# Two transformer layers: expert results scattered into token order for the second attention, and a first attention that opens with tokens, with the keys' ones written by transfers

### Which function is being tuned?

```python
# layer 0
h = layernorm(x) * (1 + ca) + sa
latent = (h @ W_k + h @ W_v) @ W_down_kv
k, v = latent @ W_up_k, latent @ W_up_v          # 16 heads of 8
scores = q @ k.T / sqrt(d) * exp(-0.01 * abs(i - j))
x = x + ga * (softmax(scores) @ v) @ W_o
h = layernorm(x) * (1 + cb) + sb
top_p, top_i = top_k(softmax(router(h)), 2)       # 8 experts
expert_out = gelu(h @ w1[e] + b1[e]) @ w2[e] + b2[e]
x = x + gb * sum_k(top_p[k] * expert_out[top_i[k]])
# layer 1
x = x + ga * window_attention(modulated layernorm(x))   # windows of 32, 16 heads of 8
x = x + gb * glu_expert_of_top1(modulated layernorm(x)) # 8 experts
```

### What does the change do?

First attention: the first sequence is loaded ahead of the constants and its statistics come first on VectorE; the memsets into the keys' stacks are replaced by four transfers from a tile of ones; the other memsets come after the first statistics. Rows of `xs` grow from 128 to 132 elements and carry the number of a row in the new `yd`, one number for each of the token's two choices, so the modulated tokens are written twice. The places are no longer stored. First experts: each tile's results are scattered by two indirect transfers into `yd`, in token order; padding rows carry a number out of bounds and are skipped. Second attention: the arithmetic on places and the gathers are gone, two plain loads a sequence take their place, the first sequence is loaded ahead of the constants, and the second is mixed before the maxima of the first.

```diff
-        h2 = [sb(f"ro_h{i}", [P, NC, D]) for i in range(2)]
+
+        h2 = [[sb(f"ro_h{i}{k}", [P, NC, NARROW]) for k in range(2)] for i in range(2)]
...
+                sp.dma_start(xin[0][:], x[0].rearrange("(c p) d -> p c d", p=P)).then_inc(x_in[0], 16)
+                sp.dma_start(mcol[0][:], cols[0]).then_inc(x_in[0], 16)
...
-                    sp.dma_start(place_out[b], place2[b % 2][:]).then_inc(place_done[b % 2], 16)
...
-                load_x(0)
                 load_x(1)
-                for dst, src in ((triu[:], k_prefix), (wr[:], w_router), (iota[:], k_iota[0:1, :].to_broadcast([P, NE])),
+                for dst, src in ((triu[:], k_prefix), (token[:], k_token), (wr[:], w_router), (iota[:], k_iota[0:1, :].to_broadcast([P, NE])),
                                  (base[:], k_base.unsqueeze(0).to_broadcast([P, NE])),
                                  (rbias[:, 0:NE], router_b.unsqueeze(0).to_broadcast([P, NE])),
                                  (rbias[:, NE:], lang_b.unsqueeze(0).to_broadcast([P, 4]))):
                     sp.dma_start(dst, src).then_inc(route_in, 16)
-                sp.wait_ge(cleared, 9)
+
+                sp.wait_ge(unit, 1)
+                for par in range(2):
+                    for a in range(2):
+                        sp.dma_start(stack_k[par][HALF * a + KMAX:HALF * a + KEXP].rearrange("p s i (n k) -> p (s i n) k", k=P),
+                                     ones16[0:KEXP - KMAX, :].unsqueeze(1).to_broadcast([KEXP - KMAX, 2 * NH // 2 * NC, P]))\
+                            .then_inc(ones, 16)
                 store_parts(0, 0)
                 store_parts(0, 1)
...
-                pe.wait_ge(cleared, 9)
-                pe.wait_ge(turned, 4)
-                pe.wait_ge(route_in, 16 * 6)
-                pe.wait_ge(blank, 1)
+                pe.wait_ge(turned, 3)
                 for name, p in first_uses():
                     does[name](p)
+                pe.wait_ge(cleared, 5)
+                pe.wait_ge(blank, 1)
+                pe.wait_ge(route_in, 16 * 7)
+                pe.wait_ge(turned, 4)
+                pe.wait_ge(ones, 64)
                 pe.wait_ge(stack_in[0][0], 16 * 4)
...
-                act.wait_ge(route_in, 16 * 6)
-                nc.scalar.activation(triu16[:], triu[:], ACT.Copy).then_inc(turned, 1)
...
+                act.wait_ge(route_in, 16 * 7)
+                nc.scalar.activation(triu16[:], triu[:], ACT.Copy).then_inc(turned, 1)
...
-                for par in range(2):
-                    nc.vector.memset(vx[par][:, :, :, HD:HD + 1], 1.0).then_inc(cleared, 1)
-                    nc.vector.memset(vx[par][:, :, :, HD + 1:], 0.0).then_inc(cleared, 1)
-                    for a in range(2):
-                        nc.vector.memset(stack_k[par][HALF * a + 32:HALF * a + HALF], 1.0).then_inc(cleared, 1)
+                nc.vector.memset(ones16[:], 1.0).then_inc(unit, 1)
                 nc.vector.memset(half[:], -0.5)
-                nc.vector.memset(pot[:], 0.0).then_inc(cleared, 1)
-                nc.vector.memset(lang[:, :, 4:5], 0.0)
-                nc.vector.memset(both[:, NC], 0.0)
-                nc.vector.memset(ones16[:], 1.0)
-                nc.vector.memset(zero[:], 0.0).then_inc(blank, 1)
-                dve.wait_ge(const_in, 160)
+
+                def clear():
+                    for par in range(2):
+                        nc.vector.memset(vx[par][:, :, :, HD:HD + 1], 1.0).then_inc(cleared, 1)
+                        nc.vector.memset(vx[par][:, :, :, HD + 1:], 0.0).then_inc(cleared, 1)
+                    nc.vector.memset(pot[:], 0.0).then_inc(cleared, 1)
+                    nc.vector.memset(lang[:, :, 4:5], 0.0)
+                    nc.vector.memset(both[:, NC], 0.0)
+                    nc.vector.memset(zero[:, :, 0:D], 0.0)
+                    for rows_of_two in h2:
+                        for k in range(2):
+                            nc.vector.memset(rows_of_two[k][:, :, D:].bitcast(U32), NOBODY)
+                    nc.vector.memset(zero[:, :, D:].bitcast(U32), NOBODY).then_inc(blank, 1)
...
-                        nc.vector.tensor_copy(at[:, 1], idxf[:])
                         for k in range(2):
-                            last = nc.vector.tensor_reduce(at[:, 0, :, k], picked[:, k], AX.X, ALU.add)
+                            nc.vector.tensor_scalar(h2[b % 2][k][:, :, D].bitcast(U32), token[:], float((k * NB + b) * S), None,
+                                                    ALU.add)
+                        for k in range(2):
+                            last = nc.vector.tensor_reduce(place2[:, :, k], picked[:, k], AX.X, ALU.add)
                         last.then_inc(ranked, 1)
...
-                dve.wait_ge(route_in, 16 * 6)
-                nc.vector.tensor_copy(first[:], base[:]).then_inc(based, 1)
                 for p in range(2):
                     statistics(p)
                     shift(p)
+                    if p == 0:
+                        clear()
                     decay(p, 0)
                     decay(p, 1)
+                dve.wait_ge(route_in, 16 * 7)
+                nc.vector.tensor_copy(first[:], base[:]).then_inc(based, 1)
...
-                    nc.gpsimd.tensor_tensor(h2[b % 2][:], xn2[:], mod2[:, 1].unsqueeze(1).to_broadcast([P, NC, D]),
+                    nc.gpsimd.tensor_tensor(xn2[:], xn2[:], mod2[:, 1].unsqueeze(1).to_broadcast([P, NC, D]),
                                             ALU.mult).then_inc(scaled2, 1)
                     pool.wait_ge(scaled2, b + 1)
-                    nc.gpsimd.tensor_tensor(h2[b % 2][:], h2[b % 2][:], mod2[:, 0].unsqueeze(1).to_broadcast([P, NC, D]),
-                                            ALU.add).then_inc(h2_ready, 1)
+                    for k in range(2):
+                        nc.gpsimd.tensor_tensor(h2[b % 2][k][:, :, 0:D], xn2[:], mod2[:, 0].unsqueeze(1).to_broadcast([P, NC, D]),
+                                                ALU.add).then_inc((h2_ready, twin_ready)[k], 1)
 
                 def scatter(b, c):
                     pool.wait_ge(placed, b + 1)
+                    pool.wait_ge(twin_ready, b + 1)
                     for k in range(2):
                         nc.gpsimd.indirect_dma_start(
                             out=xs[:, :], out_offset=bass.IndirectOffsetOnAxis(ap=pos2[b % 2][:, c, k:k + 1], axis=0),
-                            in_=h2[b % 2][:, c, :], in_offset=None).then_inc(scattered[b % 2], 16)
-
-                pool.wait_ge(cleared, 9)
+                            in_=h2[b % 2][k][:, c, :], in_offset=None).then_inc(scattered[b % 2], 16)
...
-        xt = [sb(f"xt{i}", [P, 2, WIDE if glu else D]) for i in range(DEEP)]
+        xt = [sb(f"xt{i}", [P, 2, WIDE if glu else NARROW]) for i in range(DEEP)]
...
-                        if glu:
-                            sp.wait_ge(stored[t % 4], 32 * ((t - DEEP) // 4 + 1))
+                        sp.wait_ge(stored[t % 4], 32 * ((t - DEEP) // 4 + 1))
                     sp.dma_start(xt[k][:], xs[bass.ds(row, TILE), :].rearrange("(p c) d -> p c d", c=2)).then_inc(x_in[k], 16)
                     sp.dma_start(wall[k][:], pack[ex]).then_inc(w_in[k], 16)
...
-                    if not glu:
-                        pool.dma_start(ys[t * TILE:(t + 1) * TILE, :].rearrange("(p c) d -> p c d", c=2), ysb[t % 4][:])\
-                            .then_inc(stored[t % 4], 16)
-                        continue
 
                     for c in range(2):
                         nc.gpsimd.indirect_dma_start(
                             out=ys[:, :], out_offset=bass.IndirectOffsetOnAxis(
-                                ap=xt[t % DEEP][:, c, 3 * D:3 * D + 1].bitcast(mybir.dt.uint32), axis=0),
-                            in_=ysb[t % 4][:, c, :], in_offset=None, bounds_check=NB * S - 1, oob_is_err=False)\
+                                ap=xt[t % DEEP][:, c, number:number + 1].bitcast(mybir.dt.uint32), axis=0),
+                            in_=ysb[t % 4][:, c, :], in_offset=None, bounds_check=top * NB * S - 1, oob_is_err=False)\
                             .then_inc(stored[t % 4], 16)
...
+                    for k in range(2):
+                        sp.dma_start(y[p % 2][:, :, k, :], yd[(k * NB + p) * S:(k * NB + p + 1) * S, :].rearrange("(c p) d -> p c d", p=P))\
+                            .then_inc(gathered[p % 2], 16)
                     sp.dma_start(mgate[p % 2][:], mix_gates[p].unsqueeze(0).to_broadcast([P, D])).then_inc(side_in[p % 2], 16)
...
+                load(0)
+                for dst, src in ((ident[:], k_ident), (head[:], k_head), (band[:], k_band), (edge[:], k_edge),
+                                 (tile[:], k_tile), (pick[:], k_pick), (sumw[:], k_sum), (wqkv[:], w_qkv),
+                                 (wout[:], w_out)):
+                    sp.dma_start(dst, src).then_inc(const_in, 16)
+
```

(93 more changed lines are left out.)

35 lines of the change are left out of this document (10 added, 25 removed).

### What did one profiled run look like?

The page is one execution under the profiler, slowest core; times in us unless marked ns, Lnnn a source line. Parts: engine busy times, 40 slices in busy tenths (PEclk is TensorE's granted clock), DMA queues, the critical chain, the costliest instruction groups (busy, mean ns, idle before and its releaser), DMA issues. The chain is left out here.

```text
span 2433.5 us, 56041 instructions
## 1 busy us (share of the span) xinstructions
PE 1972.2 (81%) x20256; PEld 1212.8 (50%) x20256; DVE 1523.7 (63%) x5288; ACT 1186.0 (49%) x2431; POOL 1093.6 (45%) x1020
## 2 busy tenths in 40 slices
PE   1498889888888888888872999925898889928997
PEld 0133333333333333333332999923676777727997
DVE  4477787788787888788742211233676667645665
ACT  0156665666665666666651444413455454413332
POOL 0544465665565565555433111125356565342333
PEclk6589997999998999899995999965887777859999
DMA  2334233334233333233113777622123322138772
GB/s 56 122 128 133 89 120 106 104 106 130 91 120 109 102 123 112 91 116 111 47 34 117 255 228 233 208 62 83 46 63 74 73 78 70 47 131 305 246 253 94
DMA packets 200237, 293.13 MB, mean 120 GB/s; under 512 B 46044, under 2 KB 161157, under 8 KB 193692
## 3 DMA queue, kind: packets, MB, share of 16 engines
q1 hardware_dynamic: 181660, 246.38, 32.8%
q0 software_dynamic: 18304, 43.16, 5.1%
HBM read 189.31 MB, written 99.09 MB: 119 GB/s over the span
## 5 line engine op out<-in xcount | busy, mean ns | idle before, releaser
L915 DVE CUSTOM_DVE_ANT_0 sd<-pmax,late 128x512 f32<-128x512 f32 x1024 | 675.2, 682 | 159.5 <-PE pmax L583 158.7
L771 ACT ACTIVATE pt<-psco 128x512 f32<-128x512 f32 x1024 | 556.0, 596 | 255.0 <-PE psco L611 250.7
L1172 POOL TENSOR_TENSOR sdc<-sd,cmax 128x512 f32<-128x512 f32 x256 | 266.3, 1040 | 421.3 <-DVE cmax L915 385.7
L621 PE MATMUL pot<-pt,vx 128*16 128x512 f32 x2048 | 291.0, 642 | 11.2 <-ACT oTs L777 11.2
L583 PE MATMUL pmax<-stack_k,stack_q 48*128 48x512 bf16 x1024 | 247.4, 409 | 33.9 <-DVE full L906 15.7
L606 PE MATMUL psco<-stack_q,stack_k 51*128 51x128 bf16 (+2 forms) x1536 | 183.7, 280 | 87.7 <-ACT pt L771 81.5
L1329 PE MATMUL e_phid<-e_xT,e_wall 128*128 128x256 f32 x896 | 235.6, 385 | 3.2 <-DMA e_wall<-pack 2.9
L611 PE MATMUL psco<-ident,sdc 128*128 128x128 f32 x1024 | 232.2, 310 | 0.0
L1344 PEld LDWEIGHTS e_py<-e_wall,e_act_out 128*128 128x128 f32 x1792 | 217.4, 192 | 5.7
L1344 PE MATMUL e_py<-e_wall,e_act_out 128*128 128x128 f32 x1792 | 217.8, 275 | 0.0
L1431 DVE TENSOR_TENSOR e_ysb<-e_py,e_wall 128x256 f32<-128x256 f32 x112 | 47.6, 425 | 244.9 <-PE e_py L1344 244.9
(11 more groups left out here) (276 smaller groups left out, 3413.7 us busy)
## 6 DMA issues: line engine op xcount, KB each, us to landing
e_wall<-pack SPq DMA_DIRECT2D x72, 578.0 KB, 4.4
e_wall<-pack SPq DMA_DIRECT2D x40, 836.0 KB, 6.4
stack_q<-bounceq SPq DMA_DIRECT2D x64, 384.0 KB
stack_k<-bouncek SPq DMA_DIRECT2D x64, 384.0 KB
e_xt<-xs SPq DMA_DIRECT2D x40, 388.0 KB, 3.5
bounceq<-partsq SPq DMA_DIRECT2D x32, 384.0 KB
bouncek<-partsk SPq DMA_DIRECT2D x32, 384.0 KB
e_xt<-xs SPq DMA_DIRECT2D x72, 128.0 KB, 2.1
```

Of the source, the lines that this page charges most:

```text
L621: last = nc.tensor.matmul(pot[32 * j:32 * j + 16, :], vx[b % 2][:, c, 4 * u + j, :], pt[g % 2][:, j, :], start=(c == 0), stop=(c == NC - 1 ...
L771: nc.scalar.activation(pt[g % 2][:, j, :], src[:], ACT.Exp).then_inc(sco_free, 1)
L915: nc.vector.tensor_tensor_reduce(out=sd[g % 2][:, place(j), :], in0=src[:], in1=late[:, o:o + S], scale=1.0, scalar=LOWEST, op0=ALU.mult, ...
L1172: nc.gpsimd.tensor_tensor(sdc[:, g % NSD], sd[g % 2][:, :, c * P:(c + 1) * P], cmax[:, u % 2, c, :].unsqueeze(2).to_broadcast([P, 4, P]), ...
```

### What were the times without the change?

| | before |
|---|---|
| measured, median of 3 | 2444.32 us (2442.98 to 2458.96) |
| profiled execution, own time | 2435.38 us |
| its span | 2433.5 us |
| mean granted TensorE clock | 0.872 |
| TensorE matmuls busy | 1972.2 us (81%) |
| VectorE busy | 1523.7 us (63%) |
| ScalarE busy | 1186.0 us (49%) |
| GpSimd busy | 1093.6 us (45%) |

### What was predicted before the run?

The prediction took each attention's opening, with TensorE idle, as where the change acts, and TensorE as busy in the steady part. 28 + 23 + 10 + 4 - 4 - 3 = 58 us, from 2444 to 2386 us, between 2366 and 2407.

### What happened to the run time?

Change in run time: -2.5%.

| | before | after |
|---|---|---|
| median of the timed runs | 2451.29 us (2442.98 to 2458.96) | 2383.97 us (2381.52 to 2385.63) |
| ratio of the times | | 0.9749, 95% interval 0.9719 to 0.9779 |
| profiled execution: span | 2433.5 us | 2379.7 us |
| mean granted TensorE clock | 0.872 | 0.888 |
| PE / DVE / ACT / POOL busy | 1972.2 / 1523.7 / 1186.0 / 1093.6 us | 1968.3 / 1490.9 / 1185.0 / 1088.7 us |

The change made the kernel faster by 2.5%.

What follows compares the result with a forecast made beforehand.

Steps and rivals of the forecast that it cites:

- the three large terms: Gains forecast at the attentions' openings: 28 us in the first, 23 and 10 us in the second.
- two of the small terms: Steady part without the other gathers, 4 us gained; GpSimd's longer tail in the first experts, 4 us lost.
- The first opening: First attention's start: without VectorE's four memsets the constants set the start, TensorE begins near 43.5; 28 us gained.
- The second opening: Second attention's start: plain loads let mixing start near 1620, 19 us, plus 3.5 from GpSimd's free queue; some 23 us.
- 10 us for the order: Second attention: mixing the second batch before the first's maxima closes about 10 us of gap before TensorE's second transposition.
- The gathers in the steady part: Steady part, TensorE busy 300.6 of 340 us, GpSimd with slack: losing the other gathers gives about 4 us.
- a tail of 4 us: First experts: two scatters a tile fit GpSimd's time; only its tail grows, by about 4 us, a loss.
- the feared loss to contention with the weights: First experts: scattered stores compete for DMA queues, 72 tiles grow 1.2 us each, 86 us lost, 2468 us; slower by over 1%: 0.02.
- The first attention's body: First attention: the third modulation on GpSimd and rows of 132 elements add perhaps 3 us.
- +4 and -4: Gain of about 4 us from losing the steady part's gathers; loss of about 4 us from the first experts' tail.

### Why was the prediction right?

**The main cause.** The kernel became faster because both attentions open sooner: the first because transfers write the ones that VectorE's memsets had written, the second because plain loads and a new order replace gathers that had to wait for row arithmetic. Both compute scores twice, first for their maxima and then exactly, and the stretch from the first to the last exact scores is called the steady part. In the traces the three opening terms are 30.8 us (first attention, up to its first exact scores), 21.1 us (second attention, up to TensorE's first transposition) and 12.9 us (from there to its first exact scores), 64.8 together; all the rest of the program took 10.9 us more, and the span fell by 53.8 us, from 2433.5 to 2379.7. The measured time fell from 2451.29 to 2383.97 us, ratio 0.9749 (0.9719 to 0.9779). The forecast was 2386 us.

**How close the sum was, and what of it was luck.** The forecast was a gain of 58 us on a kernel of before at 2444 us. The traces show 53.8 us and the medians 67.3, the latter from 2451.29 us. That the end came within 2 us of the forecast is luck in part: the gain by the medians is 9 us larger than forecast and the kernel of before 7 us slower than the 2444 us it started from. The mechanism of the three large terms held; two of the small terms did not, as told below.

**The first opening: 28 us forecast, 30.8 found.** The forecast said that VectorE's four memsets into the keys' stacks held the stage, and that without them the constants would set the start, with TensorE at 43.5; it began at 41.96, 29.5 us sooner than the 71.44 of before. With only the memsets put back in place of the transfers, the exact scores began 27.7 us later than in the changed kernel and the kernel took 2406.44 us. One thing in the argument was weak: it measured the gain by TensorE's first instruction. In that same run TensorE's first transposition was at 42.75, within 1 us of the changed kernel's, and nearly all of the gain was gone, since VectorE reached the projection at 72.34 instead of 46.03, and the exact scores began at 129.8, against 102.1 in the changed kernel and 132.9 before. Loading the tokens first and taking the statistics first, alone, is worth the 3.1 us between that run and the kernel of before. The number came out because in the kernel of before both events hung on the same memsets.

A memset of 8192 elements is listed as 6.88 us with 1.76 us of idle time ahead of the next one, 8.64 us in all, and four of them make 34.6 us. The Trainium skill, VectorE: DVE Perf Modes, "Zero memsets can be issued as uint32 (trn2)", says that a memset takes a cycle per element whatever the type. By its clock of 0.96 GHz (the Trainium skill, Trainium Kernel Development and Optimization, "NeuronCore Architecture") that is an estimated 8.5 us. The trace agrees if the 1.76 us called idle belong to the memset; the 2048-element memset of the second attention, 1.76 us with 0.38 of idle, fits as well. Only 3 of the 32 rows that each memset wrote had to hold ones.

**The second opening: 23 us forecast, 21.1 found, and 10 us for the order, 12.9 found.** The forecast said that the mixing of the experts' results waited for row arithmetic and gathers, and the first standard deviation for more gathers. With gathers put back for the first two sequences alone, TensorE began 11.8 us later into the stage and the kernel took 2394.17 us; the remaining 9.3 us of the 21.1 come, by subtraction, from the tables and the row arithmetic that only the kernel of before has. No run isolated them, but the traces show its first gather 9.2 us later into the stage, 6 of them row arithmetic. 3.4 of the 11.8 us were the first standard deviation standing behind gathers in GpSimd's queue, where 3.5 had been forecast. The forecast for the order was that mixing the second sequence before the maxima of the first closes about 10 us of TensorE's idle time ahead of its second transposition. That idle time was 10.27 us before and 1.46 after. With only the order undone (constants loaded ahead of the first tokens, the second sequence mixed after the maxima of the first, both halves of the scores for maxima ahead of the second transposition) it was 10.23 us again, the exact scores began 11.5 us later, and the kernel took 2394.14 us. The times of these two kernels, timed apart from the changed one, would not tell these costs from their scatter of up to 1%; the traces do.

**The gathers in the steady part: 4 us forecast as gain, none found.** This term was wrong. With gathers again for sequences 2 to 15 GpSimd was busy 226.44 us in the second attention's steady part, not 134.11, the part took 436.0 us against 437.2, and the kernel 2377.53 us. TensorE is the busiest engine there, 392 us in both, and GpSimd's time was slack. The forecast itself had named that slack, and gave no reason for its 4 us. The Trainium skill, DMA: Bandwidth & Descriptors, "SWDGE vs HWDGE vs iDMA", gives plain transfers to the queues of SyncE and ScalarE and irregular ones to GpSimd. Here the scatter into token order is what makes the loads plain: at the opening plain loads on SyncE's queue were worth 11.8 us against gathers on GpSimd, in the steady part nothing.

**The first experts: a tail of 4 us forecast as loss, none found.** This term was wrong too. It took the last scatters to be what closes the stage. The last addition on VectorE is at 1597.60 us before and 1573.12 after, and the second attention's first load follows 9.7 and 9.5 us later. The last scatter was issued 3.3 us after that addition, the plain store 0.7 us after it, and yet the stage closed no later. Two things in the traces bear on it. The profile puts SyncE's wait at the end of the stage down to TensorE's sequencer, in both kernels, and that wait ends some 9 us after the last addition, over 5 us after the last scatter was issued; what TensorE's sequencer does in that time is not settled. And the last four scatters were all padding and moved 0.00 MB, where the two last plain stores moved 0.26 MB, so a tail with rows to write was not measured. In the body, two scatters of 0.98 us fitted into the tile as forecast: 265.0 against 265.8 us from the first to the last activation, and the feared loss to contention with the weights did not come.

**The first attention's body: 3 us forecast as loss, not settled.** The two traces differ by 6.7 us, but five traces with the same code there spread from 1125.1 to 1135.4 us around the 1128.7 of before, 1130.4 in the mean, so most of the 6.7 us belongs to this one trace. Whether the third operation a sequence on GpSimd and the longer rows cost anything is below what these traces can tell. The 2.9 us lost between the second attention's last exact scores and the first activation of the second experts are another matter: all five traces took longer there, 70.5 to 74.8 us against 69.0, with and without gathers. Why is open; the forecast has no such term.

So the two terms for which nothing was found, +4 and -4, cancelled, and the opening terms, which carry the sum, were each right to within 3 us.

### What carries over to other kernels?

Price an opening by the event that the steady work hangs on, not by the first instruction of the busiest engine: here nearly the same early first transposition (41.96 and 42.75) came with 30.8 us of gain in one kernel and with 3.1 in another. A constant that only a few rows need was better written by transfers, which ran beside the projections, than by memsets on the engine that the opening waited for: 27.7 us. Gathers cost where the other engines had nothing else to do, 11.8 us at the opening; in the steady part, which GpSimd doesn't bound, 92 us more of them cost nothing that could be measured, and removing them brought nothing.

### What did the runs show of the hardware that was not expected?

The four transfers of ones took 7.01 us of SyncE's queue to issue, some 1.75 each (0.72 to 2.76), where transfers of whole tiles beside them took 0.43. Each of them writes three rows in pieces of 128 elements. They were also slow to land. The transfers view of the changed kernel from 29 to 60 us, in 40 slices (busy share of the DMA engines in tenths, then GB/s):

```profile
DMA  0199788759997912211111111111100005999993
GB/s 0 24 274 167 145 350 268 172 178 391 402 391 211 227 16 15 24 19 19 19 19 19 19 19 19 19 19 19 16 0 0 0 11 185 340 334 344 346 342 139
```

For some 11 us, up to about 51.5 us, hardly anything but the ones moved, at 19 GB/s and a share of 0.1 to 0.2, where the loads before them reached 402 GB/s. It cost nothing that shows here, because the first parts of the queries were ready for the queue only at 54.0 us. From the last byte of the ones to that issue lie 2.5 us. The Trainium skill, DMA: Bandwidth & Descriptors, "Why a DMA increments its semaphore by 16 and not by 1", says that a transfer is spread over the largest number of engines, up to 16, that divides the slowest dimension of both sides, which is 3 here. The trace agrees: from 39.85 to 51.50 us the share is 0.16, and 3 engines of 16 would be 0.19.

Stages with identical code spread over 10 us of 1130 (1125.1 to 1135.4) from one kernel's trace to the next, and the kernel of before spread from 2418.11 to 2450.89 us in seven runs on one chip. A difference of a few us in a long stage, read from one pair of traces, is no finding.
